# Graph attention over 8192 nodes: the residual product moves from the projection stage into the attention units, and each row is searched in fewer segments

**Profiler page.** How to read it: one execution, slowest core, us unless ns; L and a number is a source line. 1 busy time by engine, 2 the same in 40 slices (tenths; PEclk the granted TensorE clock), 3 DMA queues, 4 the chain that set the end, 5 groups by cost and what they waited for, 6 DMA issues and landing times.

```text
span 2711.4 us, 27617 instructions
## 1 busy us (share of the span) xinstructions
PE 1225.7 (45%) x5305; PEld 924.7 (34%) x5306; DVE 2204.6 (81%) x5479; ACT 1247.0 (46%) x4898; POOL 1492.3 (55%) x1649
## 2 busy tenths in 40 slices
PE   6990013404325267434525524432351353618885
PEld 4660012403314145323413422421241242416664
DVE  3449969799999998999998988988998951259992
ACT  1320030202235498757547446453542565926663
POOL 4772656656664776777777477367446437720000
PEclk9995556757656576666666666665665666759898
DMA  3664656676675777778787687678668614477660
GB/s 113 196 233 174 215 133 171 182 195 175 232 210 164 229 244 223 209 225 246 225 232 240 195 242 239 193 221 230 204 193 223 209 45 99 97 214 184 155 155 3
DMA packets 226531, 512.82 MB, mean 189 GB/s; under 512 B 98280, under 2 KB 116400, under 8 KB 224208
## 3 DMA queue, kind: packets, MB, share of 16 engines
q1 hardware_dynamic: 151280, 319.60, 36.4%
q0 software_dynamic: 74960, 191.61, 28.6%
q10 hardware_dynamic: 144, 0.13, 0.0%
HBM read 475.19 MB, written 36.03 MB: 189 GB/s over the span
## 4 chain that ended last, share of the span: by engine, by line
DMA 48%; issue 18%; DVE 11%; PE 10%; POOL 8%; ACT 2%; SPq 1%; POOLq 0%; DVEq 0%; ACTq 0%; PEldq 0%
DMA adj_sb<-in_adj_dram 32%; DMA arena<-table,arena 9%; POOL arena L491 7%; DMA arena<-table,own 5%; DVE work L617 3%; DVE work L613 2%; PE banks L1055 2%; ACT arena L944 2%; PE banks L1049 2%; PE banks L1098 1%; PE banks L1052 1%; PE banks L1148 1%; PE banks L1138 1%; DVE adj_sb L822 1%; DMA lists<-arena,rank 1%
## 5 line engine op out<-in xcount | busy, mean ns | idle before, releaser
L491 POOL DMA_INDIRECT arena<-table,arena x943 | 978.8, 1038 | 365.4 <-issue 229.3
L1076 PE MATMUL banks<-arena,ident 128*128 128x256 f32 x1268 | 413.5, 500 | 1247.0 <-DVE arena L753 1247.0
L944 ACT ACTIVATE arena<-arena,prob 128x32 f32<-128x32 f32 x4024 | 859.5, 306 | 2.0
L1076 PEld LDWEIGHTS banks<-arena,ident 128*128 128x128 f32 x1268 | 322.2, 260 | 1336.6 <-issue 1001.4
L613 DVE MAX8 work<-adj_sb 128x8 f32<-128x176 f32 (+30 forms) x833 | 593.4, 789 | 84.3 <-DMA adj_sb<-in_adj_dram 83.8
L617 DVE FIND_INDEX8 work<-work,adj_sb 128x8 uint32<-128x176 f32 (+30 forms) x833 | 645.4, 797 | 0.0
L939 ACT ACTIVATE prob<-pre 128x104 f32<-128x104 f32 (+26 forms) x63 | 20.3, 322 | 988.9 <-DVE pre L737 988.9
L1082 PE MATMUL banks<-arena,ident 128*128 128x256 f32 x1006 | 315.8, 444 | 113.1 <-ACT arena L944 112.5
L491 POOL DMA_INDIRECT arena<-table,own x194 | 203.1, 1047 | 160.2 <-DMA arena<-table,own 52.4
L1082 PEld LDWEIGHTS banks<-arena,ident 128*128 128x128 f32 x1006 | 198.0, 213 | 218.5 <-ACT arena L944 197.6
L753 DVE TENSOR_TENSOR arena<-arena,prob 128x768 f32<-128x768 f32 (+7 forms) x158 | 183.2, 1209 | 0.0
(11 more groups left out here) (140 smaller groups left out, 1837.0 us busy)
## 6 DMA issues: line engine op xcount, KB each, us to landing
adj_sb<-in_adj_dram SPq DMA_DIRECT2D x504, 512.0 KB
arena<-dst_rows SPq DMA_DIRECT2D x16, 2048.0 KB, 8.4
arena<-table,arena POOLq DMA_INDIRECT x943, 3.6
table<-arena POOLq DMA_DIRECT2D x32, 264.0 KB, 2.9
arena<-in_x_dram SPq DMA_DIRECT2D x32, 256.0 KB, 3.0
resid<-arena POOLq DMA_DIRECT2D x32, 256.0 KB, 2.6
out_dram<-arena POOLq DMA_DIRECT2D x32, 256.0 KB, 2.8
work<-table SPq DMA_DIRECT2D x8, 1024.0 KB, 11.2
```

The lines of the kernel that those rows point to most:

```text
L491: pool.indirect_dma_start(gath[:, un.slot(k), :], None, table[:, :], bass.IndirectOffsetOnAxis(ap=rec[:, k, 0:1], axis=0), bounds_check=N ...
L944: last = s.activation(g, g, ACT.Copy, scale=prob[:, b, k * H + h:k * H + h + 1])
L1076: last = m.matmul(ps_sum[:, u % 2, :], ident[:, :], gath[:, un.slot(k), 0:HD], start=(k == 0), stop=False)
```

**Timings so far.**

| what | us |
|---|---|
| median of 3 runs | 2717.73 |
| profiled execution, its own time and its span | 2713.25, 2711.4 |
| front stage (TensorE busy from about 20 to 205); of 100 to 150 us: PE busy, DVE busy | 49.37, 27.05 (81 DVE instructions, nine a unit) |
| attention units, 500 to 1000 us: DVE busy, ACT busy, PE busy | 470.61, 194.75, 185.93 |
| attention units, 1500 to 2000 us: DVE busy, ACT busy, PE busy | 455.17, 247.18, 203.16 |
| DVE waiting for ranks from PE (line 703), 300 to 2250 us | 36.5 in 4 waits, the longest 16.0 |
| dense tile 0, from the load of its adjacency rows to the end | 2397.28 to 2711.4 |

**Computes.**

```python
h = max(layernorm(x), 0)                      # x: (8192, 256)
g = (h @ W.T).reshape(8192, 8, 32)            # 8 heads of 32
s_src = einsum('nhd,hd->nh', g, a_src); s_dst = einsum('nhd,hd->nh', g, a_dst)
attn = s_src[:, None, :] + s_dst[None, :, :] + adj[:, :, None] * We[:, 0] + be
attn = where((adj > 0)[:, :, None], attn, -inf)
attn = softmax(leaky_relu(attn, 0.2), axis=1)
out = x + einsum('ijh,jhd->ihd', attn, g).reshape(8192, 256) + h @ Wr.T + br
```

**Modification.** The front stage no longer computes `dst_rows` by 256 thin matmuls or the residual. It keeps the rectified, turned rows in memory (`normed`). Destination scores are collected in `sd_all` and turned at the end of the stage by four transposes. The residual of each 128-row tile is made later: `normed` and x are loaded by ScalarE's queue, TensorE sums the Wr product, br and x in one accumulation (the last two by multiplying with the identity), ScalarE copies it out and stores it into `out` and `resid`. Four tiles are done ahead of the first unit, then two in each unit. The segments are 624 in all, the gather ring has 83 slots in place of 86, and for a group whose ranks are used in the same unit the ranking comes ahead of the softmax.

```diff
-GSLOTS = 86
+GSLOTS = 83
-SEGS = {1: (45, 2.2), 2: (30, 1.8), 3: (22, 1.8), 8: (18, 1.6), 14: (14, 1.8), 32: (9, 1.8)}
+SEGS = {1: (35, 2.3), 2: (26, 2.0), 3: (19, 2.0), 4: (17, 1.9), 8: (14, 2.1), 14: (12, 1.8), 16: (9, 2.0), 24: (9, 2.1), 32: (7, 2.0),
+        48: (7, 1.6)}
...
+        group.at_once = group.placed_at == group.ranked_at
...
# GpSimd, front stage
-                    pool.wait_ge(S["dst_copied"], u + 1)
-                    pool.dma_start(dst_rows[:, bass.ts(u, 2 * P)].rearrange("h (b p) -> h b p", b=2),
-                                   dst_sb[0:H, q, :, :]).then_inc(S[f"dst_out{q}"], 16)
-                    pool.wait_ge(S["res_done"], u + 1)
-                    nc.gpsimd.tensor_tensor(rt_sb[:, q, :, :], rt_sb[:, q, :, :],
-                                            br_all[:, :].unsqueeze(1).to_broadcast([P, 2, HD]), ALU.add
-                                            ).then_inc(S["br_added"], 1)
-                    pool.wait_ge(S["br_added"], u + 1)
-                    pool.dma_start(by_unit(resid, u), rt_sb[:, q, :, :]).then_inc(S[f"res_out{q}"], 16)
-                    pool.dma_start(by_unit(out, u), rt_sb[:, q, :, :]).then_inc(S[f"res_out{q}"], 16)
+                    pool.wait_ge(S["hnT_done"], u + 1)
+                    pool.dma_start(normed[bass.ts(u, 1), :, :].rearrange("a p n -> (a p) n"),
+                                   hnT[:, q, :, :].rearrange("p b n -> p (b n)")).then_inc(S[f"normed_out{q}"], 16)
...
# VectorE, front stage
+                v.tensor_copy(sd_all[:, bass.ts(u, 2), :], hd_sb[:, q % 2, :, HD:ROW])
                 v.tensor_tensor(s_all[:, bass.ts(u, 2), :], hd_sb[:, q % 2, :, ROW:ROW + H],
                                 be_all[:, :].unsqueeze(1).to_broadcast([P, 2, H]), ALU.add).then_inc(S["s_done"], 1)
-                v.tensor_tensor(rt_sb[:, q % 2, :, :], ps_res[:, q % 2, :, :], x_sb[:, q, :, :], ALU.add
-                                ).then_inc(S["res_done"], 1)
...
# VectorE, units
+                at_once = [group for group in groups if group.at_once and group.ranked_at == un.u]
-                while done_finds < found[un.u] - 1:
+                while done_finds < found[un.u] - (not at_once):
...
+                for group in at_once:
+                    count(group)
...
# ScalarE
+            def load_residual(t):
+                b = t % 2
+                if t >= 2:
+                    act.wait_ge(S[f"res_out{b}"], 32 * (t // 2))
+                act.dma_start(hx_sb[:, b, 0:IN], normed[t // 2, :, b * IN:(b + 1) * IN]).then_inc(S[f"hx_in{b}"], 16)
+                act.dma_start(hx_sb[:, b, IN:2 * IN], x[bass.ts(t, P), :]).then_inc(S[f"hx_in{b}"], 16)
+            def residual(t):
+                b = t % 2
+                act.wait_ge(S["res_ps"], t + 1)
+                s.activation(hx_sb[:, b, IN:2 * IN], ps_res[:, b, :], ACT.Copy).then_inc(S["res_done"], 1)
+                act.wait_ge(S["res_done"], t + 1)
+                act.dma_start(out[bass.ts(t, P), :], hx_sb[:, b, IN:2 * IN]).then_inc(S[f"res_out{b}"], 16)
+                act.dma_start(resid[bass.ts(t, P), :], hx_sb[:, b, IN:2 * IN]).then_inc(S[f"res_out{b}"], 16)
+                if t + 1 < TILES and t:
+                    load_residual(t + 1)
...
             prepare(units[0])
             for un in units:
                 if un.u + 1 < len(units):
                     prepare(units[un.u + 1])
+                if RES_FIRST + 2 * un.u < TILES:
+                    residual(RES_FIRST + 2 * un.u)
                 exps(un)
+                if RES_FIRST + 2 * un.u + 1 < TILES:
+                    residual(RES_FIRST + 2 * un.u + 1)
...
# TensorE, front stage (maps)
-                        m.matmul(ps_hd[:, q, b, :], rows, w_all[:, c, 0:272], start=(c == 0), stop=(c == 1))
-                    for c in range(2):
-                        rows = hnT[:, q, b, c * P:(c + 1) * P]
-                        m.matmul(ps_dst[0:H, q, b, :], w_all[:, c, HD:ROW], rows, start=(c == 0), stop=(c == 1))
-                    for c in range(2):
-                        rows = hnT[:, q, b, c * P:(c + 1) * P]
-                        last = m.matmul(ps_res[:, q, b, :], rows, w_all[:, c, 272:528], start=(c == 0), stop=(c == 1))
+                        last = m.matmul(ps_hd[:, q, b, :], rows, w_all[:, c, 0:272], start=(c == 0), stop=(c == 1))
...
# TensorE, around each unit's sums
+                for c in range(2):
+                    m.matmul(ps_res[:, b, :], hx_sb[:, b, c * P:(c + 1) * P], w_all[:, c, 272:528], start=(c == 0), stop=False)
+                m.matmul(ps_res[:, b, :], ident[:, :], br_all[:, :], start=False, stop=False)
+                m.matmul(ps_res[:, b, :], ident[:, :], hx_sb[:, b, IN:2 * IN], start=False, stop=True
+                         ).then_inc(S["res_ps"], 1)
```

More of the change, by code:

```diff
@@ L65 @@
 LATE = 3
+RES_FIRST = 4
 GROUP = 8
@@ L172, in gat_kernel @@
     dst_rows = nc.dram_tensor("dst_rows", (H, N), F32, kind="Internal").ap()
+    normed = nc.dram_tensor("normed", (UNITS, P, 2 * IN), F32, kind="Internal").ap()
     with ExitStack() as ctx:
@@ L188, in gat_kernel @@
         ps_hd = banks[:, 2:6, 0:ROW + H].rearrange("p (u b) n -> p u b n", u=2)
-        ps_dst = banks[:, 2:6, 384:512].rearrange("p (u b) n -> p u b n", u=2)
-        ps_res = banks[:, 6:8, :].rearrange("p u (b n) -> p u b n", b=2)
+        ps_res = banks[:, 4:6, 0:HD]
+        ps_dst = banks[:, 6, :]
         ps_w, ps_w2 = banks[:, 6, :], banks[:, 7, :]
@@ L206, in gat_kernel @@
         we_all = sb("we_all", [P, H])
-        seg_base = {(n, w): sb(f"seg_base{n}", [P, n * 8]) for n, w in sorted({(so.segs, so.power) for so in sources})}
+        seg_base = {(n, w): sb(f"seg_base{n}_{int(10 * w)}", [P, n * 8]) for n, w in sorted({(so.segs, so.power) for so in sources})}
         s_all = sb("s_all", [P, TILES, H])
@@ L215, in gat_kernel @@
         adj_sb = sb("adj_sb", [P, 2, N])
-        arena = sb("arena", [P, GSLOTS * ROW + 4 * WIDE])
+        arena = sb("arena", [P, max(GSLOTS * ROW + 4 * WIDE, 3 * N)])
         gath = arena[:, 0:GSLOTS * ROW].rearrange("p (k r) -> p k r", r=ROW)
@@ L251, in gat_kernel @@
         rinv = sb("rinv", [P, 2, H])
-        w_flat = w_all[:, :, :].rearrange("p c n -> p (c n)")
-        out_sb = w_flat[:, 0:OUTS * HD].rearrange("p (b n) -> p b n", n=HD)
+        out_sb = [w_all[:, c, 0:HD] for c in range(2)] + [spare(HD) for c in range(2)]
+        hx_sb = sb("hx_sb", [P, 2, 2 * IN])
+        dealt_flat = dealt[:, :, :].rearrange("p b w -> p (b w)")
+        sd_all = dealt_flat[:, 0:TILES * H].rearrange("p (t h) -> p t h", h=H)
+        sd_turned = dealt_flat[:, TILES * H:TILES * H + 512]
         pad_row = prob[0:PAD, 0, 0:ROW]
@@ L270, in gat_kernel @@
         hd_sb = part(2 * 2 * (ROW + H)).rearrange("p (u b n) -> p u b n", u=2, b=2)
-        rt_sb = part(2 * 2 * HD).rearrange("p (u b n) -> p u b n", u=2, b=2)
-        dst_sb = part(2 * 2 * P).rearrange("p (u b n) -> p u b n", u=2, b=2)
         stat = part(4 * 12).rearrange("p (u b n) -> p u b n", u=4, b=2)
@@ L284, in gat_kernel @@
         h_sb = [work[:, 0:TILES * D], work[:, TILES * D:2 * TILES * D]]
-        ot_sb = sb("ot_sb", [D, 2, P])
+        ot_sb = hx_sb[0:D, :, 0:P]
         umax = sb("umax", [P, 2])
@@ L298, in gat_kernel @@
             "x_in0", "x_in1", "x_in2", "x_in3", "x_free", "bn_done", "mv_done", "sd_done", "eps_set", "rstd_done", "hn_done", "hnT_ps", "hnT_done",
-            "proj_done", "hd_copied", "dst_copied", "s_done", "res_done", "br_added",
-            "hd_out0", "hd_out1", "res_out0", "res_out1", "dst_out0", "dst_out1", "pad_set", "pad_out", "base_set",
+            "proj_done", "hd_copied", "s_done", "normed_out0", "normed_out1", "hx_in0", "hx_in1", "res_ps", "res_done",
+            "hd_out0", "hd_out1", "res_out0", "res_out1", "dst_ps", "dst_turned", "dst_out", "pad_set", "pad_out", "base_set",
             "lower_set", "consts_set",
@@ L449, in _ @@
             pool.dma_start(table[0:PAD, :], pad_row).then_inc(S["pad_out"], 16)
-            pool.wait_ge(S["small_in"], 48)
             with pool.Fori(0, UNITS // 2) as i:
@@ L456, in _ @@
                     pool.dma_start(by_unit(table[PAD:PAD + N, :], u), hd_sb[:, q, :, 0:ROW]).then_inc(S[f"hd_out{q}"], 16)
-                    pool.wait_ge(S["dst_copied"], u + 1)
-                    pool.dma_start(dst_rows[:, bass.ts(u, 2 * P)].rearrange("h (b p) -> h b p", b=2),
-                                   dst_sb[0:H, q, :, :]).then_inc(S[f"dst_out{q}"], 16)
-                    pool.wait_ge(S["res_done"], u + 1)
-                    nc.gpsimd.tensor_tensor(rt_sb[:, q, :, :], rt_sb[:, q, :, :],
-                                            br_all[:, :].unsqueeze(1).to_broadcast([P, 2, HD]), ALU.add
-                                            ).then_inc(S["br_added"], 1)
-                    pool.wait_ge(S["br_added"], u + 1)
-                    pool.dma_start(by_unit(resid, u), rt_sb[:, q, :, :]).then_inc(S[f"res_out{q}"], 16)
```

(76 more changed lines are left out.)

**Effect.** The kernel now needs 6.2% more time.

The changed kernel takes 2886.55 us (median of 9 runs, 2878.14 to 2904.42) against 2717.88 (10 runs): a ratio of 1.062, 95% interval 1.0597 to 1.0643. The profiled execution took 2889.01 us, its span is 2887.4. There is still one dense tile: the wider segments flagged nothing.

A forecast was written before the change was run, and what follows sets the result against it. The prediction took TensorE to bound the front and VectorE, over 90% busy, the units, with late tiles awaiting adjacency pieces. Sum: 2718 - 70 - 40 - 10 + 12 = 2610 us, 8 times in 10 within 2560 to 2655.

The forecast's parts named there:

- VectorE's chain should bind at about 3.3 us: Front stage: with TensorE down to about 2.6 us a unit, VectorE's normalisation chain sets the pace at about 3.3 us.
- 70 us saved: Front stage: 32 units, each taking about 5.5 us before, save about 70 us, all of it on the path.
- I charge 12 us: Units: the residual's return, with its TensorE and ScalarE work and 32 MB of transfers, was forecast to cost 12 us.
- the 3.5 and 0.5 forecast: Units: residual work per tile, about 3.5 us of TensorE and half a microsecond of ScalarE, on engines less than half busy.
- The transfers: Units: the residual's 32 MB of transfers slow gathers and adjacency pieces; counted within the 12 us charge.
- A segment costs 0.19 us: Finds in the units: each segment costs 0.19 us, so 209 fewer give 39 us.
- 40 us in all of 80 counted: Units: fewer segments and narrower sorting give 80 us, 40 counted because late tiles wait for adjacency pieces.
- The second dense tile: A wider segment holding eight neighbours of some row flags its tile, adding 314 us: about 2920 us.
- The way to the slower side that I named: Strongest route to the other side: a second dense tile, about 2920 us; slower overall was given 0.05.
- The 10 us for the earlier ranking: Ranking placed earlier was forecast to save 10 us.

**Why the prediction was wrong.**

The forecast was 2610 us, a clear gain; measured was 2886.55, a loss of 169 us. The savings were nearly right and the costs were not.

**Main cause.** The loss is the price of taking the residual out of the front: its operand has to be stored from the front and fetched back in the units, and both were put into in-order queues at places where other work stood ahead of them or behind them. Undone one after the other, the costs are:

- 104 us for the order of two stores in the front: with GpSimd's store of the rectified rows (`normed`) put ahead of its table store, 2886.55 becomes 2782.97.
- 72 us for ScalarE's turns in the units: with its copies and stores of the residual put off until TensorE has mostly finished, and loads asked for two tiles ahead, 2711.07.
- 59 us for the residual's transfers: with these cut to a sixteenth, 2652.19. What they take from other traffic and how long TensorE waits for them were not separated.
- 32 us for the remaining work, issues and small transfers: with the residual left out of the units, 2620.14.

What is then left of the change, the shorter front and the fewer segments, saves 98 us against the 2718 before; 267 - 98 is the 169 measured.

**"VectorE's chain should bind at about 3.3 us" a unit in the front, 70 us saved: this step failed first.** I asked which engine would be the busiest once TensorE's matmuls were gone, and overlooked the new store. In the changed kernel the rectified copy of a unit waits for the store of the unit two before it; GpSimd issues that store behind the table store, and so behind a copy that ScalarE makes later. The loop takes 6.55 us where a unit had taken 5.5, and the front became 29 us longer. With the two stores exchanged alone a unit takes 3.36 us, and the first find begins 66 us earlier than in the kernel before: the figures I had, for a kernel that was not the one built. The `normed` store of 256 KB lands a median of 3.9 us after its issue; GpSimd's two stores of 256 KB a unit in the kernel before took a median of 2.6 and 2.8. The Trainium skill, "DMA: Bandwidth & Descriptors", section "Anatomy of one DMA — SWDGE (gpsimd) path", fits 2.0 us plus bytes over 436 GB/s, which would be an estimate of 2.6 us for 256 KB. The trace before agrees with it, that of the changed kernel does not; why the store became slower stays open.

**"I charge 12 us" for the residual in the units: this step failed by more.** It cost about 163 us (72 + 59 + 32). The work itself was sized right: 3.6 us of TensorE and 0.38 of ScalarE per tile, against the 3.5 and 0.5 forecast. The reason given for the low price, engines less than half busy, was wrong. ScalarE was idle because it waited for VectorE (988.9 us before), and its spare time lies ahead of the exponential, while the residual puts its waits on the path from one unit's weighting to the next unit's exponential: 18.3 us from the end of unit 9's weighting to unit 10's exponential, for 3.3 us of ScalarE's instructions. In the units where ScalarE weights 14 slots that path is nearly as long as the unit itself (24 us of weighting in a period of 29), so there the wait adds to the period, 42.5 us in place of 29.3. In units 0 to 7, which are long for other reasons, only 10 us were lost. VectorE's wait for the exponential rose from 21.8 us to 207.6; with ScalarE's turn put off alone it was 54.9, and the kernel took 2806.06.

**The transfers.** I named them and mis-sized them. With the stores exchanged and ScalarE's turn put off, cutting the residual's transfers to a sixteenth gave 59 us; VectorE's wait for adjacency pieces fell by 40 us (147.1 to 106.9) and TensorE's for the residual's loads by 82 (174.4 to 91.9). How much of the 59 each of them is was not shown.

**"A segment costs 0.19 us", 40 us in all of 80 counted: right.** The segments alone gave 36 us. The reason was right as well: VectorE's busy time fell by 73 us, and it waited 36 longer for adjacency pieces, so that in the last units nothing was won.

**The second dense tile: did not come.** The way to the slower side that I named was not the one that happened. The 10 us for the earlier ranking were not tried alone.

**The clock was a consequence.** The mean granted clock of the front fell from 1.00 to about 0.70, a mix of the two levels, 1.2 and 2.4 GHz, with TensorE busy 30 to 33 us of 50, and the W product's mean matmul rose from 398 to 599 ns. With the two stores exchanged and the same matmuls it is 1.00 again, at 36.08 us busy of 50.

**What to carry to other kernels.**

When the binding engine is relieved, do not look only for the next busiest one: follow each buffer round, from its writer through the queue that stores it to the landing that frees it, and see what stands ahead of that store in its queue. Work given to an engine that is "half idle" can cost by where its wait falls in that engine's order; find out what the engine is waiting for in its idle time, and put the new work behind something that is already done. And data that is stored to be fetched again is not free where transfers are already awaited: here a sixteenth of the residual's transfers in place of all gave back 59 us.

**What the runs showed that was not expected.**

Two statements exchanged on GpSimd moved the kernel by 104 us, 3.6%. With TensorE busy about the same share of 50 us in the front, 33 as made and 36 with the stores exchanged, the mean granted clock was 0.69 in one kernel and 1.00 in the other. The busy share hides a difference in work: 96 matmuls ran in the first stretch and 174 in the second, each of them longer at the lower clock. No run was made to tell how the clock follows from that.
